# Attention sums of a graph network: VectorE reads the transposed weights in PSUM, from one region for all groups

**Trace summary.** The page is one execution under the profiler, slowest core; times in us unless marked ns, Lnnn a source line. Parts: engine busy times, 40 slices in busy tenths (PEclk is TensorE's granted clock), DMA queues, the critical chain, the costliest instruction groups (busy, mean ns, idle before and its releaser), DMA issues. The chain is left out here.

```text
span 7275.7 us, 85739 instructions
## 1 busy us (share of the span) xinstructions
PE 4972.8 (68%) x19622; PEld 2474.0 (34%) x19623; DVE 4871.8 (67%) x7905; ACT 2414.3 (33%) x4221; POOL 5059.3 (70%) x4723
## 2 busy tenths in 40 slices
PE   0998899777778677799766288886886554555110
PEld 0443566454545223233111055552332221121100
DVE  3887778799999566455100566657997555999543
ACT  0000566566666233222222132223432222332221
POOL 0776767577777677677677188887774776776677
PEclk9999999899999677555566577778987665788555
DMA  8122343211211233222233222223332332232222
GB/s 151 47 50 52 80 108 110 82 53 50 52 50 50 73 98 98 57 61 61 76 97 98 63 72 73 77 64 81 89 90 64 85 83 78 74 77 66 69 69 55
DMA packets 492031, 543.01 MB, mean 75 GB/s; under 512 B 235943, under 2 KB 270313, under 8 KB 491848
## 3 DMA queue, kind: packets, MB, share of 16 engines
q1 hardware_dynamic: 341418, 469.93, 23.0%
q0 software_dynamic: 150528, 72.11, 5.8%
HBM read 362.40 MB, written 223.99 MB: 81 GB/s over the span
## 5 line engine op out<-in xcount | busy, mean ns | idle before, releaser
L981 POOL DMA_INDIRECT lone_nodestab<-d_table,lone_nodesnear x784 | 781.1, 996 | 282.8 <-issue 237.0
L981 POOL DMA_INDIRECT at_xd<-in_x,at_near x392 | 602.7, 1537 | 261.8 <-DMA at_near<-in_dst_rows 142.7
L981 POOL DMA_INDIRECT l_got<-d_x1d,l_near x392 | 448.6, 1144 | 165.0 <-issue 117.7
L798 POOL DMA_INDIRECT d_table<-lone_sourcestab,lone_sourcesnear x392 | 411.2, 1049 | 196.3 <-issue 112.7
L981 POOL DMA_INDIRECT l_got<-d_x3d,l_near x392 | 441.7, 1127 | 148.0 <-issue 113.3
L981 POOL DMA_INDIRECT l_got<-d_x2d,l_near x392 | 390.4, 996 | 199.4 <-issue 119.1
L669 PE MATMUL ps<-hot_lo,hot_w 128*128 128x512 bf16 x2351 | 509.1, 380 | 7.9 <-DVE hot_lo L642 7.8
L2135 POOL DMA_INDIRECT out<-fi_res,fi_near x392 | 385.2, 983 | 181.4 <-issue 118.8
L981 POOL DMA_INDIRECT p_got<-d_tx,p_near x392 | 401.5, 1024 | 157.6 <-issue 115.8
L981 POOL DMA_INDIRECT p_xd<-in_x,p_near x392 | 403.1, 1028 | 153.2 <-issue 114.5
L981 POOL DMA_INDIRECT p_got<-d_hd,p_near x392 | 395.1, 1008 | 156.5 <-issue 113.0
(11 more groups left out here) (393 smaller groups left out, 13442.8 us busy)
## 6 DMA issues: line engine op xcount, KB each, us to landing
l_got<-d_x_lone SPq DMA_DIRECT2D x147, 256.0 KB, 3.3
pairrow<-in_dst_line SPq DMA_DIRECT2D x98, 256.0 KB, 7.4
d_x_lone<-lone_sourcesx SPq DMA_DIRECT2D x98, 256.0 KB
lone_nodesx<-in_x SPq DMA_DIRECT2D x98, 256.0 KB
out<-lone_nodesx SPq DMA_DIRECT2D x98, 256.0 KB, 2.0
d_xs<-gathered SPq DMA_DIRECT2D x49, 256.0 KB
lone_sourcesx<-d_xs SPq DMA_DIRECT2D x49, 256.0 KB
d_t0s<-lone_sourcestr SPq DMA_DIRECT2D x49, 256.0 KB
```

The costliest lines, as they stand in the source:

```text
L798: nc.gpsimd.indirect_dma_start(out=D.table.rearrange("n (c a) -> (n c) a", a=1), out_offset=bass.IndirectOffsetOnAxis(ap=near[:, r, q:q + ...
L981: nc.gpsimd.indirect_dma_start(out=out[:, q], out_offset=None, in_=source, in_offset=bass.IndirectOffsetOnAxis(ap=ids[:, q:q + 1], axis=0) ...
```

**Timings so far.**

| what | value |
|---|---|
| time, median of 3 runs | 7283.95 us (7281.48 to 7296.12) |
| profiled execution, its own time | 7277.47 us |
| its span | 7275.7 us |
| busy in the span: TensorE matmul, VectorE, ScalarE, GpSimd | 68%, 67%, 33%, 70% |
| stretch with the weight copies | 4173.8 to 4852.7 us |
| 4174 to 4874 us, busy: TensorE, VectorE, ScalarE, GpSimd | 605.90, 461.96, 203.25, 578.43 us |
| mean granted clock of TensorE there | 0.78 |

**Task.**

```python
alpha = ex / denom[d2]
o = jax.ops.segment_sum(xh[s2] * alpha[:, :, None], d2, num_segments=n)
o = jnp.mean(o, axis=1) + gat_b
return _leaky(o, NEG_ACT)
```

**Modification.** The copy on ScalarE and the SBUF tile are left out. `at_al` becomes a view of PSUM bank 0, the same 72 columns for every group, and VectorE takes its operands from there. TensorE's weight transposes of a group wait for `own` of the group ahead (semaphore `wide_step`) in place of the copy of the group ahead; VectorE waits for the transposes themselves.

```diff
-        al = t("at_al", [P, 2, S, ALPHAS])
+        al = bank(0)[:, 0:ALPHAS * S].rearrange("p (s h) -> p s h", s=S)
...
-                    dve.wait_ge(m["al_done"], g + 1)
+                    dve.wait_ge(m["al_t"], g + 1)
                     after(dve, m["wide_t"], g * 2 - 2)
                     by = lambda x: x.unsqueeze(2).to_broadcast([P, S, HEADS, C])
-                    wt = lambda k: al[:, r % 2, :, HEADS * k:HEADS * k + HEADS].unsqueeze(3).to_broadcast([P, S, HEADS, C])
-                    nc.vector.tensor_copy(W.countE[:, bass.ds(g, 1)], al[:, r % 2, :, 2 * HEADS].unsqueeze(1))
+                    wt = lambda k: al[:, :, HEADS * k:HEADS * k + HEADS].unsqueeze(3).to_broadcast([P, S, HEADS, C])
+                    nc.vector.tensor_copy(W.countE[:, bass.ds(g, 1)], al[:, :, 2 * HEADS].unsqueeze(1))
...
-                    hold(pe, m["al_done"], g)
+                    hold(pe, m["wide_step"], g * 3 + 5)
...
-                def a(i, r, g):
-                    yield 4
-                    after(act, m["wide_step"], g * 3 + 2)
-                    act.wait_ge(m["al_t"], g + 1)
-                    nc.scalar.activation(al[:, r % 2], bank(0)[:, 0:ALPHAS * S].rearrange("p (s h) -> p s h", s=S),
-                                         ACT.Copy).then_inc(m["al_done"], 1)
-
...
-                ring_loop(act, GROUPS, [a], [], [b], [c])
+                ring_loop(act, GROUPS, [], [], [b], [c])
```

More of the change, by code:

```diff
@@ L1548, in attention_sums @@
         parts = [t(f"at_u{k}", [C, G_ROWS])[:] for k in (0, 1)]
-        names = ("al_t", "al_done", "wide_step", "wide_t", "pf_done", "mm", "carry", "u_done", "back", "x1_done")
+        names = ("al_t", "wide_step", "wide_t", "pf_done", "mm", "carry", "u_done", "back", "x1_done")
         m = {n: sem("at_" + n) for n in names}
```

**Outcome.** New time over old: 1.0179, so slower.

The kernel takes 7415.45 us (7407.53 to 7420.30, 8 runs) against 7284.99 us before (7260.72 to 7296.65, 8 runs): ratio 1.0179, 95% interval 1.0165 to 1.0192. It is 130 us slower. Of the kernel with the wait alone, further down, one run of four took 8003.62 us where the others took 7437.97 to 7446.45; its ratio is of those three.

A forecast was written before the change was run, and what follows sets the result against it. TensorE and VectorE were to pace the attention stage through the new wait: loops of 16.1 us a group (+59 us over 49 groups) and 15.2 us (+15 us). It took 15.7 us, +39 us: 7323 us, range 7290 to 7352.

The forecast's parts named there:

- the wait and its place: TensorE, in order: weight transposes wait over 4 us for VectorE's own-message product, holding back transposes back and matmuls behind them.
- what paces the stage: Attention sums: GpSimd at 14.9 us a group before; TensorE and VectorE after, at 15.7 us, +39 us.
- Longer pauses may bring TensorE a better clock and shorter matmuls: TensorE's matmuls shorten, so the loop through the residual add binds at 15.2 us a group, +15 us; 15.7 us taken.
- transposes back, 4.4 us: TensorE's transposes back, counted at 4.4 us a group in the 15.2 us loop through the residual add.
- The first loop: Product end, weight transposes 0.59, transposes back plus matmuls 10.4, scan 2.33, product 2.26, hand-overs 0.5: 16.1 us, +59 us.
- The second: Loop through the residual add: weight transposes 0.59, transposes back 4.4, residual add to product end 9.7, hand-overs 0.5: 15.2 us.
- The 10.4 us: TensorE's mean transposes back plus matmuls: 14.9 us a group less 1.9 idle, 0.6 weight transposes, 2.1 wide transposes.
- the copy bought nothing by leaving: ScalarE's copy of the weights ended no wait in the attention stretch; removing it was given no gain.
- the gathers' gain: GpSimd's gathers, mean 1558 ns, may meet less interference; buys nothing once TensorE and VectorE pace the stage.
- The side named as the strongest way to a faster kernel: Faster matmuls absorb TensorE's wait and faster gathers pace 14.5 us a group: 7264 us; faster by over 0.2% given 0.07.

**Why the prediction was wrong.**

The prediction was 7323 us, range 7290 to 7352, slower with 0.81. The measured 7415 us has the sign and not the size: +130 us, not +39.

**The main cause.** The change lets TensorE write a group's weight transposes only when VectorE has finished the `own` product of the group ahead, and TensorE comes to them before the transposes back and the matmuls. It stands idle 2.9 us a group there, and the transposes back behind it run at half the clock: 6.9 us a group, not 4.6. With that wait alone put into the old kernel, the copy and SBUF operands left as they were, the time was 7445 us against 7301 (ratio 1.020). With 24 throwaway transposes put into that pause in the changed kernel it was 7303 us (ratio 1.0005 to before).

**Right: the wait and its place.** The prediction said that the weight transposes would come up while VectorE still had the scan and `own` ahead of it and would hold the rest of TensorE's queue back. With only the place changed, the weight transposes behind the matmuls, the kernel took 7157 us. The length was put too high: over 4 us in the cycle it read, where the pause measured 2.90 us a group, and 1.95 us a group had stood ahead of the wide transposes before.

**Right: what paces the stage.** It named two loops from the end of `own` to the end of the next: one through the weight transposes, the transposes back, the matmuls and the scan (16.1 us), and one through the residual add, which waits for the transposes back (15.2 us). Both bind in the trace after: the residual add waits 275.6 / 35 = 7.9 us a group for the transposes back, and in most groups the scan then waits for the matmuls as well (21.6 us over 37 groups).

**Wrong: "Longer pauses may bring TensorE a better clock and shorter matmuls".** For this the prediction took 15.7 us, between the two loops, and not the longer one. The clock went the other way, from 0.78 to 0.69, and the matmuls got no shorter (5.52 us a group before, 5.66 after). The trace of before had a warning: after its longest pause, 5.35 us, the wide transposes took 3.65 us, not the 1.94 to 1.97 us of most groups, and the transposes back 7.08 us.

```profile
4712.53 3.65 PE L1638 MATMUL ps<-ident,at_wide 128*128 128x128 f32 x16 [5.35 <-DVE at_wide L1603]
...
4717.06 7.08 PE L307 MATMUL ps<-ident,at_u 64*128 64x64 f32 x32
```

Their granted clock, from the table by stretches of before:

```profile
4712.60:4717.30 4.70, 4.70 (x25) 4.35 (x26) 4.70 (x3) 2.11 (x3) 4.09 (x3) 0.50 0.06 14
4717.30:4724.40 7.10, 7.10 (x33) 6.94 (x34) 1.67 (x2) 0.26 (x2) 5.58 (x6) 0.50 0.45 137
```

In the cycle of before that the prediction read, the clock was 1.00 over the wide and the weight transposes, 0.84 over the transposes back and 0.57 over the matmuls. In the cycle shown of after it was 0.90 in the pause and 0.50 over the transposes back behind it. The Trainium skill, TensorE: Matmul & The Clock Gate, section Part 1: The HAM clock gate, says: "the default state is throttled, and activity releases the throttle." The trace agrees with that where the pause was filled: the clock was 1.00 in it and 0.85 over the same transposes back. In the matmuls the trace does not bear it out by itself: in that kernel too, where TensorE had idled for only 0.28 us in the cycle, they ran at a clock of 0.50, and took 5.5 us a group. Why is not shown.

**The mis-sized term: transposes back, 4.4 us.** They take 6.9 us a group after. From 4200 to 4860 us the account per group, before and after, is:

| TensorE, us a group | before | after | difference |
|---|---|---|---|
| transposes back | 207.4 / 1439 x 32 = 4.61 | 244.5 / 1131 x 32 = 6.92 | +2.31 |
| weight transposes | 30.7 / 352 x 8 = 0.70 | 29.3 / 304 x 8 = 0.77 | +0.07 |
| pause | 85.9 / 44 = 1.95 | 110.1 / 38 = 2.90 | +0.95 |
| matmuls | 245.6 / 356 x 8 = 5.52 | 209.3 / 296 x 8 = 5.66 | +0.14 |
| wide transposes | 101.4 / 704 x 16 = 2.30 | 75.0 / 603 x 16 = 1.99 | -0.31 |

The figures of before that the trace shows for the same 660 us, beside those of the wide transposes (101.4 us busy, 85.9 us idle ahead of them):

```profile
L1647 PE MATMUL ps<-at_pf,gatw 128*64 128x512 f32 x356 | 245.6, 855 | 0.0
L307 PE MATMUL ps<-ident,at_u 64*128 64x64 f32 x1439 | 207.4, 310 | 0.0
...
L1627 PE MATMUL ps<-ident,at_alpha 9*128 9x9 f32 x352 | 30.7, 210 | 0.0
```

The sum is +3.2 us, and the stage's step grew by 18.10 - 14.90 = 3.20 us. The first loop had 10.4 us for transposes back and matmuls; they measured 6.92 + 5.66 = 12.6 us, and with that the loop is 18.3 us, against 18.10 measured. The second, with 6.9 in place of 4.4, is 17.7 us. The pause by itself is the small part. The 10.4 us also had a slip in it: it was 14.9 less 1.9, 0.6 and 2.1, which is 10.3, and the wide transposes took 2.3 us, which makes it 10.1 us, as the means before have it (4.61 + 5.52).

**Right: the copy bought nothing by leaving, and the gathers' gain came to nothing here.** With the wait alone, the copy kept, the ratio to before was 1.020 (1.0165 to 1.0236), and with the copy gone 1.018 (1.0165 to 1.0192). Gathers fell from 1558 to 1182 ns, yet GpSimd then waited for ids. The side named as the strongest way to a faster kernel, faster gathers setting the pace, needs the wait gone: with the weight transposes moved behind the matmuls GpSimd paced the stage at 12.0 us a group.

The profiled executions differ by 161 us and the medians by 130 us. The account above is of the profiled ones; what in the longer one goes beyond the median was not looked into.

**What to carry to other kernels.**

When a buffer is taken away, find where its new wait stands in the waiting engine's order, and what stands behind it there: one region was enough here, and faster (7157 us), once its transposes came last, and cost 1.8% where they came early. A pause of TensorE is priced with the clock of the work that follows it: look at the granted clock behind the pauses that exist, and count that work at the slow level as well as at the fast one. Read more than one cycle: those of before had the same 32 transposes at 3.78 us and at 7.08 us. A pause filled with throwaway transposes, with every wait left as it is, separates what the wait costs by its length from what it costs by the clock.

**What the runs showed of the hardware.**

A pause of some 3 us that comes back in every group cost more by the clock than by its length. Before, TensorE was idle 1.95 us a group and had a granted clock of 0.78; after it was idle 2.90 us and had 0.69; with the pause filled it had 0.84 from 4250 to 4850 us, and did 24 transposes a group more in a shorter cycle (15.1 against 18.1 us).

Length and place of a single pause do not settle the clock behind it. Here are two pauses of 3.0 us, both ahead of the wide transposes. In the kernel before, the transposes back that followed took 4.89 us:

```profile
4682.37 1.94 PE L1638 MATMUL ps<-ident,at_wide 128*128 128x128 f32 x16 [2.99 <-DVE at_wide L1603]
...
4684.83 4.89 PE L307 MATMUL ps<-ident,at_u 64*128 64x64 f32 x32
```

In the kernel with the weight transposes behind the matmuls they took 7.09 us:

```profile
4496.04 2.37 PE L1638 MATMUL ps<-ident,at_wide 128*128 128x128 f32 x16 [3.02 <-DVE at_wide L1603]
4498.34 7.09 PE L307 MATMUL ps<-ident,at_u 64*128 64x64 f32 x32
```

What decides between them no run here separates.

GpSimd's gathers are held up by VectorE's products from SBUF and not by those that take one operand from PSUM. The kernel with the wait alone, weights in SBUF, had gathers of 1701 ns from 4200 to 4860 us; the changed kernel, at the same pace and with the weights in PSUM, had 1182 ns. Two timelines show it, VectorE's `wide` with the gathers in and around it. Before, with both operands in SBUF:

```profile
4510.77 2.29 DVE L1597 TENSOR_TENSOR at_wide<-at_hs,at_al 128x2048 f32<-128x2048 f32 x1
...
4511.96 1.98 POOL L981 DMA_INDIRECT at_xd<-in_x,at_near  x1 [0.30 <-issue]
```

With the weights in PSUM (the kernel with the weight transposes last), `wide` and then the sum of `wide` and `own`, which still has both operands in SBUF:

```profile
4512.75 2.28 DVE L1597 TENSOR_TENSOR at_wide<-at_hs,ps 128x2048 f32<-128x2048 f32 x1
...
4513.54 1.00 POOL L981 DMA_INDIRECT at_xd<-in_x,at_near  x1 [0.30 <-issue]
...
4519.98 2.27 DVE L1603 TENSOR_TENSOR at_wide<-at_wide,at_own 128x2048 f32<-128x2048 f32 x1
4520.05 3.08 POOL L981 DMA_INDIRECT at_xd<-in_x,at_near  x1 [0.30 <-issue]
```

The gather under the sum ends at 4523.13, 0.88 us behind the end of the sum at 4522.25; the one under `wide` takes its 1.00 us, where before it took 1.98 us and ended 0.88 us behind `wide`. That is so throughout: of the gathers from 4250 to 4720 us, the 32 that started under `wide` before took 1.97 or 1.98 us, and the 63 of the kernel with the weight transposes last took 0.99 or 1.00 us. The Trainium skill, GPSIMD Engine Reference, section Key points, says that GpSimd contends for its SBUF interfaces with VectorE instructions that have two SBUF inputs, and the trace agrees. Taking the weights from PSUM cost VectorE nothing in a product of 2048 elements a partition: 2276 ns for `wide` after, 2284 ns before.
